# A new order of all stages of an embedding, linear-attention and FFN kernel

### Which function is being tuned?

```python
h = take(fake_quantize_e4m3(table, block=32), tokens)      # 16384 rows of 256, f32
x = layernorm(h); q, k, v = split(x @ W_qkv)
q, k = relu(rmsnorm(q) * qn_w), relu(rmsnorm(k) * kn_w)    # 16 heads of 16
kv = einsum('bhnd,bhne->bhde', k, v)                       # one kv for each 128 tokens
out = einsum('bhnd,bhde->bhne', q, kv) / (q . k.sum(n) + 1e-6)
h = h + out @ W_out + b_out
y = layernorm(h)                                           # FFN: 256 -> 768 -> 256
h = h + (silu(y @ Wg.T) * (y @ Wu.T)) @ Wd.T               # int weights times 1/127
```

### What was edited?

The matrix products and the arithmetic on the rows stay. Each engine's list is reordered, and the groups' offsets change. In the lists `stage:k` stands for the stage on group `s - k`, in order; the order before is in the code above.

On VectorE, of the steps ahead of 34 only step 0 holds work (the masks). The loads and the preparation of the weights:

```diff
@@ -257,18 +262,17 @@
         @block.sync
         def _(sp):
             sp.dma_start(idx_all[:, :], tokens).then_inc(idx_landed, 16)
-            sp.dma_start(norm_row[:, 0, :], qn_w.partition_broadcast(P)).then_inc(small_landed, 16)
-            sp.dma_start(norm_row[:, 1, :], kn_w.partition_broadcast(P)).then_inc(small_landed, 16)
-            sp.dma_start(norm_col[:, :, :], norm_cols).then_inc(small_landed, 16)
-            sp.dma_start(bias_row[:, :], b_out.partition_broadcast(P)).then_inc(small_landed, 16)
-            sp.dma_start(wqkv_f[:, :, :], w_qkv.rearrange("(c p) n -> p c n", p=P)).then_inc(wqkv_landed, 16)
-
+            sp.dma_start(norm_row[:, 0, :], qn_w.partition_broadcast(P)).then_inc(norms_landed, 16)
+            sp.dma_start(norm_row[:, 1, :], kn_w.partition_broadcast(P)).then_inc(norms_landed, 16)
+            sp.dma_start(norm_col[:, :, :], norm_cols).then_inc(norms_landed, 16)
             for t in range(TILES):
                 sp.wait_ge(rows_landed[t][0], 16)
+            sp.dma_start(wqkv_f[:, :, :], w_qkv.rearrange("(c p) n -> p c n", p=P)).then_inc(wqkv_landed, 16)
+            sp.dma_start(bias_row[:, :], b_out.partition_broadcast(P)).then_inc(bias_landed, 16)
             sp.dma_start(wout_f[:, :, :], w_out.rearrange("(c p) n -> p c n", p=P)).then_inc(wout_landed, 16)
-            sp.dma_start(gate_i[:, :, :], w_gate.rearrange("(c p) n -> p c n", p=P)).then_inc(ffn_landed, 16)
-            sp.dma_start(up_i[:, :, :], w_up.rearrange("(c p) n -> p c n", p=P)).then_inc(ffn_landed, 16)
-            sp.dma_start(down_i[:, :, :], w_down.rearrange("(j p) n -> p j n", p=P)).then_inc(ffn_landed, 16)
+            sp.dma_start(gate_i[:, :, :], w_gate.rearrange("(c p) n -> p c n", p=P)).then_inc(gate_landed, 16)
+            sp.dma_start(up_i[:, :, :], w_up.rearrange("(c p) n -> p c n", p=P)).then_inc(up_landed, 16)
...
+            def sign_weights():
+                pool.wait_ge(wqkv_landed, 16)
+                pool.wait_ge(set_dve, 2)
+                for c in range(C):
+                    pool.tensor_tensor(wqkv_f[:, c, 0:2 * D], wqkv_f[:, c, 0:2 * D],
+                                       sign_row[:, :, :].rearrange("p a d -> p (a d)"), ALU.mult).then_inc(wqkv_scaled, 1)
...
             def high_weights():
-                for c in range(C):
-                    act.wait_ge(wqkv_scaled, 2 * c + 2)
-                    act.activation(wqkv_h[:, c, :], wqkv_f[:, c, :], ACT.Copy).then_inc(wqkv_high, 1)
+                act.wait_ge(wqkv_landed, 16)
+                act.activation(wqkv_h[:, :, 2 * D:3 * D], wqkv_f[:, :, 2 * D:3 * D], ACT.Copy,
+                               scale=W_SCALE).then_inc(wqkv_high, 1)
+                act.wait_ge(wqkv_scaled, C)
+                act.activation(wqkv_h[:, :, 0:2 * D], wqkv_f[:, :, 0:2 * D], ACT.Copy).then_inc(wqkv_high, 1)
+
+            def high_out_weights():
                 act.wait_ge(wout_landed, 16)
                 act.activation(wout_h[:, :, :], wout_f[:, :, :], ACT.Copy, scale=W_SCALE).then_inc(wout_high, 1)
 
-            def ffn_weights():
-                act.wait_ge(ffn_landed, 48)
-                act.activation(gate_w[:, :, :], gate_i[:, :, :], ACT.Copy).then_inc(ffn_w_ready, 1)
-                act.activation(up_w[:, :, :], up_i[:, :, :], ACT.Copy).then_inc(ffn_w_ready, 1)
-                act.activation(down_w[:, :, :], down_i[:, :, :], ACT.Copy).then_inc(ffn_w_ready, 1)
+            def gate_weights():
+                act.wait_ge(gate_landed, 16)
+                act.activation(gate_w[:, :, :], gate_i[:, :, :], ACT.Copy).then_inc(gate_ready, 1)
+
+            def up_weights():
+                act.wait_ge(up_landed, 16)
+                act.activation(up_w[:, :, :], up_i[:, :, :], ACT.Copy).then_inc(up_ready, 1)
+
+            def down_weights():
+                act.wait_ge(down_landed, 16)
+                act.activation(down_w[:, :, :], down_i[:, :, :], ACT.Copy).then_inc(down_ready, 1)
 
...
 
-            def scale_wqkv():
-                dve.wait_ge(wqkv_landed, 16)
-                for c in range(C):
-                    dve.tensor_tensor(wqkv_f[:, c, 0:2 * D], wqkv_f[:, c, 0:2 * D],
-                                      sign_row[:, :, :].rearrange("p a d -> p (a d)"), ALU.mult).then_inc(wqkv_scaled, 1)
-                    dve.tensor_scalar(wqkv_f[:, c, 2 * D:3 * D], wqkv_f[:, c, 2 * D:3 * D], W_SCALE, None,
-                                      ALU.mult).then_inc(wqkv_scaled, 1)
-
             def low_weights():
-                for c in range(C):
-                    dve.wait_ge(wqkv_high, c + 1)
-                    dve.tensor_tensor(wqkv_l[:, c, :], wqkv_f[:, c, :], wqkv_h[:, c, :],
-                                      ALU.subtract).then_inc(wqkv_low, 1)
+                dve.wait_ge(wqkv_high, 1)
+                dve.scalar_tensor_tensor(wqkv_l[:, :, 2 * D:3 * D], wqkv_f[:, :, 2 * D:3 * D], W_SCALE,
+                                         wqkv_h[:, :, 2 * D:3 * D], ALU.mult, ALU.subtract).then_inc(wqkv_low, 1)
+                dve.wait_ge(wqkv_high, 2)
+                dve.tensor_tensor(wqkv_l[:, :, 0:2 * D], wqkv_f[:, :, 0:2 * D], wqkv_h[:, :, 0:2 * D],
+                                  ALU.subtract).then_inc(wqkv_low, 1)
+
+            def low_out_weights():
```

More of the change, by code:

```diff
@@ L148, in lm_tower @@
         ps_d = ps("ps_d", [P, TILES, D])
-        small_landed = sem("small_landed")
+        norms_landed = sem("norms_landed")
+        bias_landed = sem("bias_landed")
         wqkv_landed = sem("wqkv_landed")
         wout_landed = sem("wout_landed")
-        ffn_landed = sem("ffn_landed")
+        gate_landed = sem("gate_landed")
+        up_landed = sem("up_landed")
+        down_landed = sem("down_landed")
         idx_landed = sem("idx_landed")
@@ L162, in lm_tower @@
         masks_ready = sem("masks_ready")
-        ffn_w_ready = sem("ffn_w_ready")
+        gate_ready = sem("gate_ready")
+        up_ready = sem("up_ready")
+        down_ready = sem("down_ready")
         idx_staged = sem("idx_staged")
@@ L259, in _ @@
             sp.dma_start(idx_all[:, :], tokens).then_inc(idx_landed, 16)
-            sp.dma_start(norm_row[:, 0, :], qn_w.partition_broadcast(P)).then_inc(small_landed, 16)
-            sp.dma_start(norm_row[:, 1, :], kn_w.partition_broadcast(P)).then_inc(small_landed, 16)
-            sp.dma_start(norm_col[:, :, :], norm_cols).then_inc(small_landed, 16)
-            sp.dma_start(bias_row[:, :], b_out.partition_broadcast(P)).then_inc(small_landed, 16)
-            sp.dma_start(wqkv_f[:, :, :], w_qkv.rearrange("(c p) n -> p c n", p=P)).then_inc(wqkv_landed, 16)
+            sp.dma_start(norm_row[:, 0, :], qn_w.partition_broadcast(P)).then_inc(norms_landed, 16)
+            sp.dma_start(norm_row[:, 1, :], kn_w.partition_broadcast(P)).then_inc(norms_landed, 16)
+            sp.dma_start(norm_col[:, :, :], norm_cols).then_inc(norms_landed, 16)
             for t in range(TILES):
                 sp.wait_ge(rows_landed[t][0], 16)
+            sp.dma_start(wqkv_f[:, :, :], w_qkv.rearrange("(c p) n -> p c n", p=P)).then_inc(wqkv_landed, 16)
+            sp.dma_start(bias_row[:, :], b_out.partition_broadcast(P)).then_inc(bias_landed, 16)
             sp.dma_start(wout_f[:, :, :], w_out.rearrange("(c p) n -> p c n", p=P)).then_inc(wout_landed, 16)
-            sp.dma_start(gate_i[:, :, :], w_gate.rearrange("(c p) n -> p c n", p=P)).then_inc(ffn_landed, 16)
-            sp.dma_start(up_i[:, :, :], w_up.rearrange("(c p) n -> p c n", p=P)).then_inc(ffn_landed, 16)
-            sp.dma_start(down_i[:, :, :], w_down.rearrange("(j p) n -> p j n", p=P)).then_inc(ffn_landed, 16)
+            sp.dma_start(gate_i[:, :, :], w_gate.rearrange("(c p) n -> p c n", p=P)).then_inc(gate_landed, 16)
+            sp.dma_start(up_i[:, :, :], w_up.rearrange("(c p) n -> p c n", p=P)).then_inc(up_landed, 16)
+            sp.dma_start(down_i[:, :, :], w_down.rearrange("(j p) n -> p j n", p=P)).then_inc(down_landed, 16)
             def turn_x(g):
@@ L309, in step @@
                     store(g)
+                g = s - 4
+                if live(g):
+                    turn_y(g)
                 g = s - 2
@@ L312, in step @@
                     turn_o(g)
-                g = s - 3
-                if live(g):
-                    turn_y(g)
                 g = s
@@ L422, in step @@
             def step(s):
-                g = s - 7
+                g = s - 3
                 if live(g):
+                    scale_rows(g)
+                g = s - 8
+                if live(g):
+                    variance_2(g)
                     rstd_2(g)
+                g = s - 11
+                if live(g):
+                    hidden_low(g, 2)
+                g = s - 6
+                if live(g):
+                    key_variance(g)
+                    key_rstd(g)
+                g = s - 10
+                if live(g):
+                    hidden_low(g, 0)
+                if s == 4:
+                    sign_weights()
+                g = s - 6
```

(229 more changed lines are left out.)

### What did one profiled run look like?

One profiled execution on the slowest core, in us unless ns is written; L12 is line 12 of the kernel. 1 busy time (PEld: TensorE's weight loads), 2 busy tenths in 40 slices (PEclk: granted clock), 3 DMA queues, 4 the chain that ended last, 5 costly groups with the idle time before them and its releaser, 6 DMA issues.

```text
span 1104.3 us, 25934 instructions
## 1 busy us (share of the span) xinstructions
PE 1002.8 (91%) x8192; PEld 820.3 (74%) x8192; DVE 770.8 (70%) x1936; ACT 671.5 (61%) x1544; POOL 836.0 (76%) x1036
## 2 busy tenths in 40 slices
PE   0679999999999999999999999999999999999998
PEld 0357777777777877877777777777777777777776
DVE  4467777777777777777777777777777777777653
ACT  2546765665666676576566566656657657656653
POOL 6458777877887887877787788788787787777644
PEclk9889999999999999999999999999999999999999
DMA  5223433433433433343343343343334334334222
GB/s 178 50 57 67 93 67 83 96 72 75 94 73 83 87 80 75 88 92 70 80 96 73 75 94 73 82 87 79 77 87 92 67 83 97 70 75 87 60 57 66
DMA packets 229030, 89.44 MB, mean 81 GB/s; under 512 B 206112, under 2 KB 224032, under 8 KB 228896
## 3 DMA queue, kind: packets, MB, share of 16 engines
q1 hardware_dynamic: 222752, 71.01, 30.6%
q0 software_dynamic: 6144, 16.79, 5.5%
HBM read 20.65 MB, written 16.78 MB: 34 GB/s over the span
## 4 chain that ended last, share of the span: by engine, by line
POOL 52%; issue 39%; PE 5%; DMA 1%; POOLq 1%; DVE 1%; ACT 0%; ACTq 0%; DVEq 0%; SPq 0%
POOL hid_l L419 14%; POOL raw L351 10%; POOL xs L361 5%; POOL q_eps L396 4%; POOL rstd L379 4%; POOL rstd L406 4%; POOL y_hl L412 3%; POOL k_var L383 3%; POOL h L368 2%; POOL var L373 1%; POOL var L400 1%; POOL v_aug L390 1%; DMA raw<-table,idx_now 1%; POOL idx_now L345 1%; PE ps_d L1048 1%
## 5 line engine op out<-in xcount | busy, mean ns | idle before, releaser
L850 DVE SCALAR_TENSOR_TENSOR hid<-ps_u,sg 128x512 f32<-128x512 f32 x192 | 132.0, 687 | 192.9 <-ACT sg L570 186.7
L419 POOL TENSOR_TENSOR hid_l<-hid,hid_h 128x512 f16<-128x512 f32 x192 | 222.1, 1158 | 53.7 <-ACT hid_h L576 51.8
L547 ACT ACTIVATE o_hl<-ps_o 128x512 f16<-128x512 f32 x64 | 38.2, 597 | 305.7 <-DVE ps_o L799 305.7
L1019 PE MATMUL ps_g<-y_t,gate_w 128*128 128x256 f16 x1536 | 199.0, 273 | 2.8 <-ACT sg L570 2.8
L1019 PE MATMUL ps_u<-y_t,up_w 128*128 128x256 f16 x1536 | 199.0, 273 | 0.0
L1048 PE MATMUL ps_d<-down_w,hid_h 128*128 128x256 f16 x768 | 177.8, 272 | 1.3 <-POOL hid_l L419 1.3
L1048 PE MATMUL ps_d<-down_w,hid_l 128*128 128x256 f16 x768 | 177.8, 272 | 0.0
L1019 PEld LDWEIGHTS ps_g<-y_t,gate_w 128*128 128x128 f16 x1536 | 149.9, 98 | 34.4 <-issue 4.4
L1019 PEld LDWEIGHTS ps_u<-y_t,up_w 128*128 128x128 f16 x1536 | 150.1, 98 | 17.9 <-issue 0.5
L351 POOL DMA_INDIRECT raw<-table,idx_now x128 | 135.3, 1057 | 24.2 <-issue 22.9
L977 PE MATMUL ps_k<-v_aug,k_relu 128*128 128x129 f32 x512 | 73.5, 287 | 59.9 <-ACT v_aug L526 59.9
(11 more groups left out here) (91 smaller groups left out, 2336.7 us busy)
## 6 DMA issues: line engine op xcount, KB each, us to landing
out<-result SPq DMA_DIRECT2D x64, 256.0 KB, 2.4
raw<-table,idx_now POOLq DMA_INDIRECT x128, 3.9
x_t<-x_hl SPq DMA_TRANSPOSE x64, 3.1
o_t<-o_hl SPq DMA_TRANSPOSE x64, 3.0
y_t<-y_hl SPq DMA_TRANSPOSE x64, 4.0
wqkv_f<-w_qkv SPq DMA_DIRECT2D x1, 768.0 KB, 7.8
gate_i<-w_gate SPq DMA_DIRECT2D x1, 768.0 KB, 4.4
up_i<-w_up SPq DMA_DIRECT2D x1, 768.0 KB, 6.2
```

The lines of the kernel that those rows point to most:

```text
L419: pool.tensor_tensor(hid_l[:, 2 * p:2 * p + 2, :], hid[:, p, :, :], hid_h[:, 2 * p:2 * p + 2, :], ALU.subtract).then_inc(hl_done, 1)
L850: dve.scalar_tensor_tensor(hid[:, p, :, :], ps_u[:, :, :], 0.5 / INT8, sg[:, n % 2, :, :], ALU.mult, ALU.mult).then_inc(hid_done, 1)
L1019: last = pe.matmul(dst[:, j, :], w[:, c, cols], y[:, half, c, :, :].rearrange("p t d -> p (t d)"), start=(half == 0 and j == 0 and c == 0) ...
```

### How long did it take before?

| what | value |
|---|---|
| median of 3 runs | 1105.74 us |
| profiled execution | 1106.28 us, span 1104.3 us |
| TensorE matmul busy | 1002.8 us, 91% |
| VectorE busy | 770.8 us, 70% |
| ScalarE busy | 671.5 us, 61% |
| GpSimd busy | 836.0 us, 76% |
| TensorE idle before kv_product, waiting for v_aug | 59.9 us of the whole span |
| mean granted clock | 0.991 of full |

### What was expected?

The prediction took TensorE to bound the kernel away from its ends. From 1105.7 us it took off 50 for the removed wait, added 13 for new waits and nothing net for the ends: 1069 us, range 1054 to 1096 us.

### Faster or slower?

New time over old: 1.0336, so slower.

The changed kernel takes 1142.74 us (median of 4 runs, 1140.57 to 1144.05) against 1105.63 us before (4 runs): a ratio of 1.0336, 95% interval 1.0318 to 1.0354. It is slower by 37 us; 1069 us had been forecast.

What follows compares the result with a forecast made beforehand.

Steps and rivals of the forecast that it cites:

- what bounds the kernel: Away from its ends TensorE sets the pace, busy 474.96 of 500 us between 500 and 1000 us; this stays.
- the prize: TensorE's idle time in kv_product, waiting for ScalarE's scaled value: some 50 us over 1000 us, 0.8 us per 16 us step.
- the wait for v_aug: TensorE's kv_product waits for the value scaled on ScalarE, 40.9 us between 200 and 1000 us before the change.
- new waits of 0.1 to 0.3 us per step: Waits the new order was expected to add in each step of 16 us, 6 to 18 us in all.
- a steady part 37 us shorter: Expected gain away from the kernel's ends, after new waits are set against the removed wait: about 37 us.
- The tightest place: VectorE's list from the end of down(2), residual_2 through residual_1: some 6.6 us, before TensorE's attend needs residual_1.
- a limit of 6.9 us: Time after the end of down(2) at which TensorE was expected to reach the attend that needs residual_1: about 6.9 us.
- The way to slower: VectorE's or GpSimd's in-order list misses its slot; steps wait over 1 us, kernel about 1120 us; chance of slower 0.12.
- the single PSUM buffers: up(2) and up(0) have only some 2.2 us each for one VectorE read; a missed slot would make steps wait.
- The ends: Kernel start and finish: perhaps 3 us back from spread weight copies, last stretch perhaps 3 us longer; net zero.
- the 2 us allowed: At the start, the first matmul, at 29.45 us before, was expected to stay within 2 us.

### Why was the prediction wrong?

**The main cause of the slowdown**: the place of `residual_1` in VectorE's list. The new order runs `offset_1` and `shift_rows`, each reading two SBUF tensors, directly ahead of `residual_1`, at the time when GpSimd runs a gather (1.07 us) and `hidden_low` (1.16 us) back to back. VectorE's instruction is held until `hidden_low` is over: `offset_1`, on 128x2 elements, took 1.82 us per step in place of 0.16. So `residual_1` came late, TensorE's `attend` behind it waited 1.77 us in each step, and the step grew from 16.30 to 17.26 us. With `residual_1` put ahead of those two stages, and nothing else changed, the kernel took 1033.0 us in place of 1142.7, and TensorE had 0.06 us idle between 120 and 1000 us. With GpSimd's gather moved away from in front of `hidden_low`, and VectorE's list as in the changed kernel, it took 1071.2 us.

**Right: what bounds the kernel, and the prize.** TensorE's matmuls were to set the pace, with 0.8 us a step to gain from the wait for v_aug. That wait did vanish between 200 and 1000 us, and the matmul time hardly changed (998.9 against 1002.8 us). The prize was somewhat larger than forecast: with `residual_1` first the step took 15.26 us, 1.04 us less than before.

**Wrong: new waits of 0.1 to 0.3 us per step, so a steady part 37 us shorter.** They measured 1.77 us. The tightest place was named correctly, the stretch of VectorE from residual_2 to residual_1. The step that failed is its length: 6.6 us against a limit of 6.9 us. It was summed from durations that the old order had given, where `offset_1` and `block_scale` happened to meet no GpSimd instruction that held them. In the new order the stretch took 8.1 us (810.42 to 818.51), of which 2.63 us are the two stalls (1.66 and 0.97 us). The limit was a little tight too: TensorE was done with what comes before `attend` at 816.88, 6.46 us after the start of the stretch. Without the stalls the stretch is 5.5 us, so the order itself had slack of about 1 us, and the 6.6 us of the forecast were 1.1 us too many for the work alone; the stalls took all of it and 1.6 us more. Busy time hides this, because a held instruction counts as busy: VectorE's rose by 107 us on the same work.

**The trace before showed the same effect, unread.** Between 200 and 1000 us GpSimd's `key_rstd`, on the way to v_aug, took 1134 ns and `key_variance` 660 ns, and about 690 and 195 ns in the changed kernel; VectorE's `add_bias` took 923 and 681 ns. The two GpSimd differences are 0.9 us a step on the very chain that ended in the 0.8 us wait:

```profile
818.35 0.91 DVE L749 TENSOR_TENSOR h<-h,bias_row 128x512 f32<-128x512 f32 x1
818.65 0.67 POOL L383 TENSOR_TENSOR k_var<-k_ssq,eps_k 128x2 f32<-128x2 f32 x1
819.26 0.68 DVE L743 TENSOR_TENSOR x_hl<-xn,x_hl 128x512 f16<-128x512 f32 x1
819.39 1.13 POOL L390 TENSOR_TENSOR v_aug<-k_var,minus_half 128x2 f32<-128x2 f32 x1
```

Here GpSimd is the one held, by `add_bias` and then by `x_low`. Since the durations of one and the same shape differed, the sum needed the neighbour on the other engine, not the mean. The Trainium skill has the rule in "SBUF — State Buffer", section "Who interferes with whom": a VectorE instruction with two SBUF inputs contends with a GpSimd instruction that reads SBUF, and one in a two-port mode contends with GpSimd. The traces agree on which instructions are hit: in the steady steps shown above two-tensor instructions took up to 2.28 us and `tensor_scalar` on 128x16 took 1.13 us in place of 0.16; statistics (0.73 us), the reduction `block_max` (0.68 us) and those with an input in PSUM (0.68 us) kept their length. Not every overlap costs: `add_bias`, with two SBUF tensors, starts 0.30 us into GpSimd's `rstd_1` (0.69 us, 128x2) in each of these steps and still takes 0.68 us.

**The way to slower was named, at about 1120 us with a chance of 0.12, and half of it held**: each step did wait for residual_1, for over 1 us. Its reason, a missed slot in an in-order list, leaves out why the slot was missed, and the single PSUM buffers had no part in it: TensorE shows no wait for them between 200 and 1000 us.

**The ends.** Forecast as net zero; TensorE's idle fell by 5.9 us in the first 120 us and rose by 0.8 us after 1000 us. The first matmul came 1.28 us later, within the 2 us allowed, and query_sums 5.8 us earlier. Issuing the load of wqkv at the start again changed the kernel to 1142.4 us, nothing that can be told from 1142.7.

**Not tried**: gather and `hidden_low` one without the other in the same place of VectorE's list; the split of weight preparation over three engines, alone in the old order; and the 0.97 us stall of `block_scale`, which is still there in the kernel of 1033.0 us and costs nothing there.

### What carries over to other kernels?

When stages are reordered over VectorE and GpSimd, a VectorE instruction with two SBUF tensors, or a `tensor_scalar` from SBUF to SBUF like the one on 128x16 here, has no fixed duration: lay both timelines side by side and look for what stands behind it. Compare the mean ns of the same shape in two traces; one that grew tenfold on the same elements, as `offset_1` did here, is a hidden wait. Shortening or moving the held instruction only passes the stall on (1138.9 and 1138.0 us); what helps is to let the instruction that another engine waits for go first (1033.0 us), or to shorten GpSimd's run at that place (1071.2 us).

### What did the runs show that was not expected?

The gather by itself held nothing. In the run with the gather moved, two instructions with two SBUF tensors ran inside it at their full speed, one of them (`offset_2`) of the same form and shape as `offset_1`; behind the gather GpSimd was idle until k_var:

```profile
816.54 1.06 POOL L362 DMA_INDIRECT raw<-table,idx_now  x1 [0.17 <-issue]
816.66 0.41 DVE L774 TENSOR_TENSOR q_sum<-q_sq 128x256 f32<-128x256 f32 x1
817.00 0.15 DVE L859 SCALAR_TENSOR_TENSOR shift<-mv,rstd 128x2 f32<-128x2 f32 x1
818.13 0.19 POOL L394 TENSOR_TENSOR k_var<-k_ssq,eps_k 128x2 f32<-128x2 f32 x1 [0.53 <-ACT sq_junk L533]
```

In the kernel before, `grid_rows` on 128x512 ran at 822.16 us, 0.34 us into a gather, in 0.68 us as well. What differs in the changed kernel is that `hidden_low` stood right behind the gather with its input ready since 813.64 us: there `shift`, started 0.63 us before `hidden_low`'s recorded start, got its turn only after it. That the waiting `hidden_low` is what holds it is an inference from these rows; no run separates the two, and it cannot be all: in one early step of the run with `offset_1` moved (89.95 us) `shift` took 0.15 us although `hidden_low` stood ready behind the gather. Two `tensor_scalar` of one column in the same place were not held, 0.32 us for both.

VectorE did not always get its turn when one GpSimd instruction ended. In the first steps of the changed kernel one `x_low` of 0.69 us took 3.18 us (24.20 to 27.38 us), while GpSimd ran the end of a gather, an index copy, `row_values` and `scale_rows`. Under y_low, with hidden_low right behind it, `scale` did get in between (the run with the gather moved). What decides this is open.
